# Latent attention as one unrolled sequence of 64 heads, with its weights folded in earlier stages

**Profiler page.** One profiled execution on the slowest core, in us unless ns is written; L12 is line 12 of the kernel. 1 busy time (PEld: TensorE's weight loads), 2 busy tenths in 40 slices (PEclk: granted clock), 3 DMA queues, 4 the chain that ended last, 5 costly groups with the idle time before them and its releaser, 6 DMA issues. The chain is left out here.

```text
span 1764.8 us, 32553 instructions
## 1 busy us (share of the span) xinstructions
PE 1560.8 (88%) x11226; PEld 1146.7 (65%) x11226; DVE 1116.6 (63%) x2648; ACT 868.7 (49%) x1914; POOL 333.4 (19%) x294
## 2 busy tenths in 40 slices
PE   6799999999999999999999998685698998888853
PEld 4576776776776776776677677364575775755543
DVE  4677887877877877887787784323232332466674
ACT  2665566565565656656557541211152553545531
POOL 3212321321321321321230221510011011040001
PEclk8899999999999999999999997797698999988886
DMA  3102102202201211211210210103100000110002
GB/s 95 51 17 65 52 17 62 65 6 59 65 25 41 65 39 27 65 48 18 65 50 15 65 18 8 36 8 119 41 1 0 0 0 0 51 36 1 1 1 74
DMA packets 125035, 65.03 MB, mean 37 GB/s; under 512 B 107168, under 2 KB 112416, under 8 KB 122176
## 3 DMA queue, kind: packets, MB, share of 16 engines
q1 hardware_dynamic: 89888, 61.33, 11.7%
q10 hardware_dynamic: 35104, 3.15, 1.5%
HBM read 56.98 MB, written 7.47 MB: 37 GB/s over the span
## 5 line engine op out<-in xcount | busy, mean ns | idle before, releaser
L942 DVE SCALAR_TENSOR_TENSOR d_act_t<-d_raw,d_taps,d_act_t 128x1024 f32<-128x1024 f32 x192 | 249.0, 1305 | 49.6 <-ACT d_act_t L490 45.0
L642 PE MATMUL d_ps<-x_feat,d_w 128*128 128x512 f32 x512 | 262.7, 650 | 1.0 <-DVE d_g_rows L916 1.0
L462 POOL TENSOR_TENSOR d_sqsum<-d_sqsum,d_sqo 128x512 f32<-128x512 f32 x64 | 81.5, 1274 | 436.6 <-ACT d_sqo L615 432.2
L642 PEld LDWEIGHTS d_ps<-x_feat,d_w 128*128 128x128 f32 x512 | 95.8, 200 | 96.2 <-issue 91.5
L687 PE MATMUL d_ps<-d_wo,d_dl 128*128 128x256 f32 x544 | 121.8, 382 | 8.1 <-ACT d_vtok L557 6.5
L431 POOL TENSOR_TENSOR d_e<-d_gb,d_future 128x512 f32<-128x512 f32 x64 | 93.6, 1491 | 181.4 <-DVE d_inv L998 163.8
L687 PEld LDWEIGHTS d_ps<-d_wo,d_dl 128*128 128x128 f32 x544 | 102.0, 190 | 34.3 <-ACT d_vtok L557 18.9
L642 PE MATMUL d_ps<-x_feat,d_wz 128*128 128x512 f32 x256 | 118.6, 596 | 0.0
L562 ACT ACTIVATE d_sz<-d_ps 128x512 f32<-128x512 f32 x64 | 38.4, 656 | 149.6 <-PE d_ps L642 149.6
L487 ACT COPY d_raw<-d_ps 128x512 f32<-128x512 f32 x128 | 74.8, 585 | 75.5 <-PE d_ps L642 73.4
L557 ACT ACTIVATE d_vtok<-d_ps,d_srk 128x128 f32<-128x128 f32 x256 | 67.7, 415 | 63.8 <-issue 62.4
(11 more groups left out here) (294 smaller groups left out, 3440.7 us busy)
## 6 DMA issues: line engine op xcount, KB each, us to landing
d_gb<-d_rows SPq DMA_DIRECT2D x16, 1024.0 KB, 5.5
d_w<-in_w SPq DMA_DIRECT2D x16, 512.0 KB, 3.4
d_wo<-in_wout SPq DMA_DIRECT2D x17, 256.0 KB, 2.8
d_wz<-in_wz SPq DMA_DIRECT2D x16, 256.0 KB, 2.8
d_blocks_u<-d_inv SPq DMA_DIRECT2D x16, 256.0 KB, 2.0
d_nblk<-d_blocks_n SPq DMA_DIRECT2D x16, 128.0 KB, 2.0
d_u<-d_blocks_u SPq DMA_DIRECT2D x128, 16.0 KB, 2.0
m_wqn<-in_m_wqn SPq DMA_DIRECT2D x1, 2048.0 KB, 8.2
```

What stands on the lines that cost most here:

```text
L462: pool.tensor_tensor(sqsum[:, :, c, :], sqsum[:, :, c, :], sqo[:, g, :, :], ALU.add).then_inc(sq_added, 1)
L642: last = pe.matmul(out, weights[:, k, f * P:(f + 1) * P], x.feat[:, k, half * 512:(half + 1) * 512], start=k == 0, stop=k == KT - 1)
L942: dve.scalar_tensor_tensor(acc, raw[:, f, :, k:k + S], taps[:, f * TAPS + k:f * TAPS + k + 1], acc, ALU.mult, ALU.add).then_inc(conv_step, 1)
```

**Old kernel.**

| | us |
|---|---|
| median of three runs | 1755.43 |
| the profiled execution, its own time | 1766.71 |
| its span in the profile | 1764.8 |
| stage 3: first key fold to the end of the last batch | 1241 to about 1538 |
| TensorE busy in the whole span | 1560.8 (88%) |
| VectorE busy | 1116.6 (63%) |
| ScalarE busy | 868.7 (49%) |
| mean granted TensorE clock | 0.916 of full speed |

**Reference program.**

```python
def _L1_attn_ref(x, Wq, Wkv_a, kv_norm_w, Wkv_b, Wo):   # 16 heads, QK_NOPE 128, QK_ROPE 64, KV_LORA 64, V_DIM 128
    q = (x @ Wq).reshape(B, S, N_HEADS, QK_DIM)
    q = jnp.concatenate([q_nope, apply_rope(q_rope)], axis=-1)
    kv = x @ Wkv_a
    c_kv, k_rope = (kv[..., :KV_LORA], kv[..., KV_LORA:])
    k_rope = apply_rope(k_rope.reshape(B, S, 1, QK_ROPE))
    c_kv = c_kv * jax.lax.rsqrt(jnp.mean(c_kv * c_kv, axis=-1, keepdims=True) + RMS_EPS) * kv_norm_w
    kv = (c_kv @ Wkv_b).reshape(B, S, N_HEADS, QK_NOPE + V_DIM)
    k_nope, v = (kv[..., :QK_NOPE], kv[..., QK_NOPE:])
    k = jnp.concatenate([k_nope, k_rope of every head], axis=-1)
    scores = jnp.einsum('bqhd,bkhd->bhqk', q, k) * scale        # causal mask, then softmax
    attn = jax.nn.softmax(scores, axis=-1)
    out = jnp.einsum('bhqk,bkhd->bqhd', attn, v).reshape(B, S, N_HEADS * V_DIM)
    return out @ Wo
```

**Modification.** The loop over batches is unrolled: the heads are numbered 0 to 63 and go through one pipeline without a meeting of the engines. Between the heads of one batch TensorE computes the queries of the next batch, one bank of 512 columns at a time, and transposes them; in heads 6 to 13 of a batch it projects the outputs of the batch before. The probabilities are divided by their row sums before they are transposed (VectorE, per head), so the product with the latent values comes out transposed already, two heads in two halves of the output partitions, and the division, transposes and copies of outputs at the end of a batch are gone. The weights of stage 3 are loaded in the layer norm after stage 0; keys are folded in the layer norms after stages 1 and 2, values inside stage 2.

```diff
 def layernorm(nc, x, stage, loads=(), fold=None):
...
         def _(pe):
+            if fold:
+                fold[0].fold_keys(pe, ps, fold[1])
             for t in range(NT):
                 pe.wait_ge(normed, t + 1)
                 turn_tokens(pe, x, ps, turned, [t])
...
+            if fold:
+                fold[0].scale_keys(act, ps, fold[1])
...
 def lora_experts(nc, x, w_dram, ar_dram, lb_dram, order_dram, latent):
...
+            latent.fold_values(pe, ps)
             for t in range(NT):
                 if t % 2 == 0:
                     pe.wait_ge(ax_done, t // 2 + 1)
...
         def _(act):
+            latent.copy_values(act, ps)
...
+    def fold_keys(self, pe, ps, k):
+        pe.wait_ge(self.w_in, 16 * len(self.loads))
+        for hd in range(H):
+            last = pe.matmul(ps[:, 4 + hd // (H // 2), (hd % (H // 2)) * LORA:(hd % (H // 2) + 1) * LORA],
+                             self.wqn[:, hd, k * P:(k + 1) * P], self.wkt[:, hd, :], start=True, stop=True)
...
+        SBANK, TBANK, QBANK, OBANK, YBANK = [0, 1], [2, 3], [6, 7], 4, 5
+        QUERY = [(c, j) for c in range(CH) for j in (2, 3, 0, 1)]
+        TURN = [(c, quarter) for quarter in range(4) for c in range(CH)]
...
+            def turn(g):
+                pe.wait_ge(pn_done, (g + 1) * CH)
...
+            def attend(p):
...
+                for keys, cols, first, last in ((0, slice(0, P), True, True), (1, slice(P, 2 * P), True, False),
+                                                (2, slice(P, 2 * P), False, True)):
                     for u in range(2):
+                        mm = pe.matmul(out[u * LORA:(u + 1) * LORA, cols], kc[:, b * CH + keys // 2, 0:LORA],
+                                       pt[:, (2 * p + u) % DEEP, keys * P:(keys + 1) * P], start=first, stop=last)
...
+            for g in range(HEADS + 4):
+                b, n = divmod(g, H)
+                if g < HEADS:
+                    scores(g)
+                    slot(b + 1, n)
+                if 2 <= g < HEADS + 2:
+                    turn(g - 2)
+                if b and 6 <= n < 14 and g < HEADS:
+                    project(b - 1, 2 * (n - 6))
+                    project(b - 1, 2 * (n - 6) + 1)
+                if g >= 4 and g % 2 == 0:
+                    attend((g - 4) // 2)
+            for m in range(CH * PAIRS):
+                project(B - 1, m)
...
+            def normalize(g):
+                dve.wait_ge(e_done, (g + 1) * CH)
+                dve.reciprocal(sums[:, g % DEEP, :], sums[:, g % DEEP, :]).then_inc(inv_done, 1)
+                dve.wait_ge(inv_done, g + 1)
+                for ch, cols in enumerate(COLS):
+                    dve.tensor_scalar(pexp[:, g % DEEP, cols], pexp[:, g % DEEP, cols], sums[:, g % DEEP, ch:ch + 1], None,
+                                      ALU.mult).then_inc(pn_done, 1)
...
+            for g in range(HEADS + 5):
+                b, n = divmod(g, H)
+                if g < HEADS:
+                    mask_scores(g)
+                    rotate(b + 1, n)
+                if 1 <= g < HEADS + 1:
+                    normalize(g - 1)
+                if b and n == 15 and g < HEADS:
+                    add_output(b - 1)
+                if g >= 7 and g % 4 == 3:
+                    copy_attended((g - 7) // 4)
+            add_output(B - 1)
...
+            if stage == 0:
+                weights = LatentWeights(nc, held, a)
+                loads = weights.loads
+            elif stage in (1, 2):
+                fold = weights, stage - 1
```

More of the change, by code:

```diff
@@ L94, in copy_turned, with layernorm @@
                         ps[:, j, :].rearrange("p (k n) -> p k n", k=KT)).then_inc(copied, 1)
-def layernorm(nc, x, stage, loads=()):
+def layernorm(nc, x, stage, loads=(), fold=None):
     with ExitStack() as ctx:
@@ L1184, with lora_experts @@
 EXP, RANK, SCALING = 8, 16, 2.0
-def lora_experts(nc, x, w_dram, ar_dram, lb_dram, order_dram):
+def lora_experts(nc, x, w_dram, ar_dram, lb_dram, order_dram, latent):
     with ExitStack() as ctx:
@@ new lines, in scale_keys, with fold_values @@
+    def scale_keys(self, act, ps, k):
+        for hh in range(2):
+            act.wait_ge(self.fold_mm, 2 * k + hh + 1)
+            act.mul(self.wq[:, k, 0, hh * 512:(hh + 1) * 512], ps[:, 4 + hh, :], QKD ** -0.5).then_inc(self.folded_a, 1)
+    def fold_values(self, pe, ps):
+        pe.wait_ge(self.w_in, 16 * len(self.loads))
+        for j in range(4):
+            if j >= 2:
+                pe.wait_ge(self.folded_v, j - 1)
+            for pair in (2 * j, 2 * j + 1):
+                for u in range(2):
+                    last = pe.matmul(ps[u * LORA:(u + 1) * LORA, 6 + j % 2, (pair % 2) * D:(pair % 2 + 1) * D],
+                                     self.wvt[:, 2 * pair + u, :], self.wo[:, 2 * pair + u, :], start=True, stop=True)
+            last.then_inc(self.vo_mm, 1)
@@ L1374, in latent_attention, with copy_values @@
+    def copy_values(self, act, ps):
+        for j in range(4):
+            act.wait_ge(self.vo_mm, j + 1)
+            act.copy(self.wvo[:, 2 * j:2 * j + 2, :].rearrange("p a n -> p (a n)"), ps[:, 6 + j % 2, :]
+                     ).then_inc(self.folded_v, 1)
 def latent_attention(nc, x, weights):
@@ L1383, in sem @@
             return x.sem("m_" + name)
-        HH = H // 2
         PAIRS = H // 2
         TR = P + S
+        DEEP = 4
+        HEADS = B * H
         ps = ctx.enter_context(nc.psum_tensor("m_ps", [P, 8, 512], F32))
[L1389 to L1392, removed]
+        wq, wkva, wvo = weights.wq, weights.wkva, weights.wvo
+        kvw, rot, mask = weights.kvw, weights.rot, weights.mask
         meps = sb("meps", [P, 1])
@@ L1421, in latent_attention, with absorbed @@
         block = ctx.enter_context(nc.Block())
         ident = x.const[:, C_ID, :]
-        N_IN = 16 * len(weights.loads)
+        SBANK, TBANK, QBANK, OBANK, YBANK = [0, 1], [2, 3], [6, 7], 4, 5
+        QUERY = [(c, j) for c in range(CH) for j in (2, 3, 0, 1)]
+        TURN = [(c, quarter) for quarter in range(4) for c in range(CH)]
+        N_Q, N_T = len(QUERY), len(TURN)
+        SLOTS = N_Q + N_T
+        N_ABS, N_ROPE = 2 * CH, 4 * 2 * CH
+        COLS = (slice(0, P), slice(P, TR))
+        def absorbed(b, q):
+            return b * N_ABS + sum(j < 2 for _, j in QUERY[:q + 1])
@@ L1425, in _, with rotated, roped @@
+        def rotated(b, q):
+            return b * N_ROPE + 4 * sum(j >= 2 for _, j in QUERY[:q + 1])
+        def roped(b, c):
+            return b * 4 * CH + 4 * (c + 1)
         @block.gpsimd
@@ L1427, in _ @@
             pool.memset(meps[:, :], 1.1920928955078125e-07).then_inc(setup, 1)
[L1428 to L1440, removed]
+            for b in range(B):
+                for q, (c, j) in enumerate(QUERY):
+                    if j < 2:
+                        continue
+                    heads = slice((j - 2) * PAIRS, (j - 1) * PAIRS)
+                    pool.wait_ge(rope_mul, rotated(b, q))
+                    pool.tensor_tensor(qc[:, c, heads, LORA:LORA + HR], r4[:, j - 2, 0, :, :], r4[:, j - 2, 1, :, :],
+                                       ALU.subtract).then_inc(rope_done, 1)
+                    pool.tensor_tensor(qc[:, c, heads, LORA + HR:], r4[:, j - 2, 2, :, :], r4[:, j - 2, 3, :, :],
+                                       ALU.add).then_inc(rope_done, 1)
         @block.scalar
         def _(act):
[L1444 to L1448, removed]
             act.wait_ge(kvc, 2)
@@ L1451, in _ @@
             act.activation(kr[:, :], kr[:, :], ACT.Sqrt, bias=meps[:, :], scale=1.0 / LORA).then_inc(kv_std, 1)
[L1452 to L1485, removed]
@@ new lines, in slot @@
+            def slot(b, n):
+                if b == B:
+                    return
+                if n < N_Q:
+                    c, j = QUERY[n]
+                    if j < 2:
+                        act.wait_ge(q_mm, b * N_Q + n + 1)
+                        act.copy(qc[:, c, j * PAIRS:(j + 1) * PAIRS, 0:LORA],
+                                 ps[:, QBANK[n % 2], :].rearrange("p (h n) -> p h n", n=LORA)).then_inc(qa_done, 1)
+                else:
+                    c, quarter = TURN[n - N_Q]
+                    act.wait_ge(qt_mm, b * N_T + n - N_Q + 1)
+                    act.copy(qt[:, b % 2, 4 * quarter:4 * quarter + 4, c * P:(c + 1) * P],
+                             ps[:, QBANK[n % 2], :].rearrange("p (h n) -> p h n", h=4)).then_inc(qt_done, 1)
@@ new lines, in exponents, with turned @@
+            def exponents(g):
+                for c, cols in enumerate(COLS):
+                    act.wait_ge(s_done, g * CH + c + 1)
+                    if g >= DEEP:
+                        act.wait_ge(p_mm, g - DEEP + 1)
+                    act.activation(pexp[:, g % DEEP, cols], ns[:, g % DEEP, cols], ACT.Exp, scale=-1.0,
+                                   bias=nmx[:, g % DEEP, c:c + 1], accum_out=sums[:, g % DEEP, c:c + 1]
+                                   ).then_inc(e_done, 1)
+            def turned(g):
```

(152 more changed lines are left out.)

159 lines of the change are left out of this document (30 added, 129 removed).

**Predicted.** TensorE was taken to set the pace in latent attention. Terms of 25, 39, 47, 47, 32, 10 and 7 us gave 207 instead of 308; less 12 returned elsewhere, the gain of 89 us made 1755.4 about 1667 us, range 1645 to 1700.

**After the run.** Run time went down by 4.4%.

The changed kernel takes 1679.87 us (median of four runs, 1674.08 to 1685.31) beside 1757.47 us for the kernel before. The ratio is 0.9559, 95% interval 0.9511 to 0.9608: about 78 us less. The forecast was 1667 us with a range of 1645 to 1700.

The account below looks back on a forecast made before the run.

Parts of the forecast that it names:

- TensorE would set the pace of woven batches: Latent attention: VectorE and ScalarE stay under TensorE's 2.9 us a head while other batches' work is woven in; about 47 us a batch.
- the weight wait: Ahead of stage 1: of the 12.7 us waiting for weights that leaves latent attention, 10 us return before stage 1's own load.
- the folds: About 18 us of folding leaves latent attention for idle TensorE time of the layer norms and LoRA, at about 2 us.
- The term that was too small: End of latent attention: 32 us for the last batch, at about 2 us a head, and 10 us for projecting and adding.
- before the first head: Start of latent attention: 25 us until the first head instead of 69.
- first batch: Latent attention: 39 us for the first of the four batches.
- two middle batches: Latent attention: 47 us for each of the second and third batches.
- imperfect overlap: Latent attention: an allowance of 7 us added to the stage's sum.
- The rival: Latent attention: the longer chain runs one head at a time, 64 heads of 5 us, 320 us, time 1790; slower 0.04.

**Why the prediction was right, and where its sum was off.**

**The main cause.** The kernel became about 78 us faster because TensorE, the busiest engine, has less to do in the latent attention stage and waits less there. With its layer norm the stage fell from 316.7 to 226.0 us; 43.5 of these 90.7 us are idle time of TensorE (56.4 to 12.9) and 47.1 are busy time (260.3 to 213.1). The busy time fell because most of the folding left the stage, the sixteen output transposes of a batch are gone (about 3 us a batch), the products with the values are shorter (0.22 us a head), and the mean granted clock of the stage rose from 0.88 to 0.96. A middle batch went from 65.3 us, of which 57 busy and partly at a reduced clock, to 49.2 us, of which 98% busy at full clock. Adding the parts of the change one after the other gave:

- Weights folded and loaded earlier, old loop kept: 289.5 us, 27.2 less, of which about 10 came back in the two stages ahead. Net 17.5 us.
- The new form of a batch, still one batch after the other: 254.3 us, 35.2 less. Of this 15.5 us lie before the first scores, where the first queries now run while VectorE normalizes and rotates the keys; the rest, nearly 20 us, are, by the trace and not by runs of their own, the division, transposes and copies of outputs that are gone, the shorter products with the values, and queries that no longer wait for GpSimd, less the 3.8 us a batch that the heads became longer.
- No meeting of the engines between batches: 242.0 us, 12.3 less.
- Other batches' queries and projections woven between the heads: 226.0 us, 16.0 less.

The four steps make 90.7 us. TensorE's idle time in the stage went with them from 56.4 us to 42.1, 33.8, 24.8 and 12.9. The pipeline's three steps, 63.5 us, are the main part; the moved weights are the smaller one. What each step gives is measured in this order and could differ in another.

**That TensorE would set the pace of woven batches held.** The forecast was 47 us for a middle batch from 50.5 us of TensorE work less 0.2 us a head; it took 49.2. The estimate for the products was right: those with the values fell from about 1.24 us for two heads (0.62 each in the timeline of before) to 0.80 us a pair, 0.22 us a head. Of the 2.2 us over, 0.9 are two waits for VectorE of 0.44 us each, when a rotation of 1.4 us, and scalings that take 1.5 us instead of 0.55 beside GpSimd's work, come between the exponentials of a head and its transpose. The other 1.3 us are busy time of TensorE above the forecast (48.3 us against 47), which no run splits.

**That the weight wait would largely return held.** The forecast was 12 us returned ahead of stage 3: 10 for this wait and 2 for the folds. Stage 1 became 8.2 us longer, and with the loads issued after stage 1's own load 9.3 us were gone again, ratio to before 0.9478 instead of 0.9559; stage 2, with the folds, became 1.9 us longer. That makes 10.1. "Trainium Kernel Development and Optimization" of the Trainium skill says under Key Constraints that transfers issued by SyncE, ScalarE and GpSimd run on the same 16 DMA engines and interleave. The trace agrees: the token ids, issued by ScalarE and not behind the weights in SyncE's queue, were used 9.1 us after their issue instead of 6.4 in the kernel before.

**The term that was too small is the end of the stage.** The forecast gave 32 us to the last batch and 10 to projecting and adding, 42 in all. It took 52.2 us (1404.5 to 1456.7). After the last scores 8 us pass in which the last heads go through exponent, reciprocal, scaling, transpose, copy and product one behind another with TensorE part idle; the sum had no term for this. Then the projection takes 9.75 us instead of 7, as the granted clock in that stretch is 0.74. The lower clock does not have to follow from the drain: with the halves not alternating the last heads drained with the same waits (1.07, 0.74, 0.57 and 0.79 us), at a clock of 1.00, and the projection took 7.17 us. What decides between the two is open. The other stretches of the stage took 0.7 us (before the first head), 1.0 (first batch) and 4.5 (two middle batches) beyond their terms, the end 10.2: 16.4 in all, of which the allowance of 7 us for imperfect overlap took in 7, so the stage proper took 216.5 us instead of the 207 of the sum. With the 10.1 us that came back ahead of it the three stages became 80.6 us shorter (431.5 to 350.9) where the sum had 89; the end of the stage is most of that difference.

**Folding was not quite free.** Folding the values inside the LoRA stage put four copies of 0.58 us ahead of an exponential on ScalarE's queue, and the routing chain on VectorE waited 2.5 us for it; the stage with its layer norm became 1.9 us longer. Only part of the wait is copying: 1.28 us of it are the load of the exponential's table, which now stands behind the copies (1210.91 to 1212.19). In the kernel before, ScalarE had made that load early, at 1188.56, while it had nothing else to do; the exponential followed at 1202.72, and VectorE waited 0.28 us for it. No run put the copies behind the exponential.

**The rival did not come.** The longer chain per head (mask, exponent, reciprocal, scaling, transpose, copy) did not run one head at a time at 5 us: heads alone took 1.8 to 1.9 us each where the old loop took 1.65, and the trace shows VectorE idle until the mask of the next head, which it does before the scaling of this one; that this order is what costs the time was not tried. With the queries and projections taken out from between the heads this wait was open, and that kernel's stage was 16 us longer; waits for the scaled probabilities are 7.0 us of this, and waits for copies between transposes 2.7. The time that the forecast gave this rival does not follow from its own terms: 25 us until the first head, 320 for 64 heads of 5 us and 10 for projecting would be 355 for the stage, 47 more than before, and with 12 us returned elsewhere the time would be about 1814 us, not 1790.

**What to carry to other kernels.**

Independent work of another batch can be placed between the steps of a chain whose engines take turns: here it filled waits of about 0.4 us a pair of heads and took 16 us off the stage. It did not raise the matrix engine's clock, which was 0.99 in the stage without it already. Look first whether an engine's own order makes the wait: VectorE sat idle here while a scaling that was ready stood behind a mask that was not. When loads are moved ahead of the stage that needs them, look at which small load they now precede; putting them behind it cost nothing here and gave 9 us. Count a pipeline's drain at its very end by itself, chain by chain (8 us here), and allow for a lower clock behind it, which the changed kernel had and three of its variants had not.

**What the hardware showed that was not expected.**

Stage 0 has the same code in all kernels and ends between 1084.7 and 1105.9 us. The granted clock goes with it. The stretch from 50 to 1080 us of the kernel before, in busy time by engine, clock and DMA:

```profile
50.00:1080.00 1030.00, 1002.62 (x8185) 728.00 (x8186) 805.74 (x1640) 599.25 (x1254) 232.73 (x216) 0.96 0.17 43
```

and of the kernel with its batches apart:

```profile
50.00:1080.00 1030.00, 1001.44 (x8323) 739.11 (x8323) 815.09 (x1658) 603.40 (x1261) 237.71 (x220) 0.98 0.17 43
```

TensorE is as busy in both, but at 0.98 it gets through 138 more instructions in the same 1030 us. It is not the chance of one execution: over the whole run the kernel with its batches apart was granted 0.944 to 0.948 in its four executions, and the unwoven one 0.934 to 0.938. The first ran on another chip than the other experiments, but the kernel before took the same on both (1749.86 and 1751.59 us). What sets this clock stays open. Differences of under 1% between two kernels are therefore read from the stage that was changed, not from the whole.

Thirty-two key products took 3.76 us in the layer norm after stage 1 (clock 1.00 there) where sixty-four took 13.91 us at the start of stage 3 before (clock 0.50, the lower of the two levels), after 12.7 us of idling: 0.12 against 0.22 us each. The other thirty-two, in the layer norm after stage 2, took 5.22 us, 0.16 each, at a clock of 0.70 and after 2.36 us of idling. So the first half of the fold cost about half of what it did before, and the second about three quarters.

The clock at the end of the stage is the third surprise: with the same waits in the drain the last projection ran at 0.74 in the changed kernel (9.75 us) and at 1.00 with the halves not alternating:

```profile
1450.04 7.17 PE L1613 MATMUL m_ps<-m_wvo,m_ot 128*128 128x256 f32 x32 [0.78 <-DVE m_ot L1715]
```

It also took 7.17 us in the unwoven kernel and in the one with its batches apart, and 9.82 us in the one with the loads later.
